# TensorE takes over every transpose of a sliding-window attention block

### What is the reference?

```python
x = x + 0.5 * ffn(layernorm(x))            # top-2 of 8 LoRA experts, rank 16
x = x + attn(layernorm(x))
x = x + 0.5 * ffn(layernorm(x))

def attn(h):
    q, k, v = split_heads(h @ wq), split_heads(h @ wk), split_heads(h @ wv)
    q, k = rotary(q), rotary(k)            # halves: x1*cos - x2*sin, x2*cos + x1*sin
    s = where((k_pos > q_pos - 1024) & (k_pos <= q_pos), q @ k.T * 128 ** -0.5, -big)
    return softmax(s) @ v @ wo
```

### What does the change do?

No DMA transpose is left. K and Q are produced transposed: the weight block is the stationary operand and the rows move, so a unit is 64 matmuls of 128 columns in place of 16 of 512. The rotary step works on that layout, with tables by column that are loaded tile by tile. The normalised rows of the later tiles, all attention outputs and all probabilities go through TensorE transposes against an identity. The transposed probabilities land in bf16 in the slot's own score region and are evicted by ScalarE (even slots) or VectorE (odd slots); the scores of slot n + 2 wait for that eviction, where they waited for the exponential. The third layer norm's rows are transposed in bf16 too. Two of the four Q units of a tile move to the tile's own slots, and the pieces of the output projection are cut anew.

```diff
-    return r % 3 if r < 4 * G else r % 6
+    return r % 3 if r < 4 * G else (0, 1, 2, 5)[r % 4]
...
+def p_by_dve(R, n):
+
+    return n % 2 == 1
...
+def p_evicted(e, K, R, n):
+
+    d = len([m for m in range(n + 1) if p_by_dve(R, m)])
+    if n + 1 > d:
+        e.wait_ge(K.S.p_eva, n + 1 - d)
+    if d:
+        e.wait_ge(K.S.p_evd, d)
...
 def pe_k(e, K, R, t, qd):
...
-    pe_unit(e, K, k_unit(R, t, qd), t, qd, K.w1, 0, NCH)
+    pe_unit_free(e, K, R, r, t)
+    for n in range(4 * NCH):
+        hh, c = divmod(n, NCH)
+        i = e.matmul(K.bank(kv_bank(r), hh * 128, hh * 128 + 128),
+                     K.w(K.w1, qd, c)[:, hh * 128:hh * 128 + 128],
+                     K.unT[t % G][:, c * 128:(c + 1) * 128], start=(c == 0), stop=(c == NCH - 1))
+    i.then_inc(K.S.kv_mm, 1)
...
     for t in range(G, R.NT):
...
+        if t + 1 < R.NT:
+            pe_tu(e, K, R, t + 1, 0)
         for qd in range(1, 4):
             pe_k(e, K, R, t, qd)
+            if qd == 1 and t + 1 < R.NT:
+                pe_tu(e, K, R, t + 1, 1)
+            if qd >= 2 and f + 1 < R.NT:
+                pe_tx(e, K, f + 1, qd - 2)
...
+def pe_q(e, K, R, i, k, c0, c1):
...
-    for c in range(c0, c1):
-        m = e.matmul(K.bank(5 + g % 2), K.unTB[i % 2][:, c * 128:(c + 1) * 128],
-                     K.w(K.w1, k, c), start=(c == 0), stop=(c == NCH - 1))
+    for n in range(c0, c1):
+        hh, c = divmod(n, NCH)
+        m = e.matmul(K.bank(5 + g % 2, hh * 128, hh * 128 + 128),
+                     K.w(K.w1, k, c)[:, hh * 128:hh * 128 + 128],
+                     K.unTB[i % 3][:, c * 128:(c + 1) * 128], start=(c == 0), stop=(c == NCH - 1))
...
 def pe_scores(e, K, R, a, h):
...
     if n >= 2:
-        e.wait_ge(S.a_exp, n - 1)
+        p_evicted(e, K, R, n - 2)
...
 def pe_av(e, K, R, a, pr):
...
-        p_landed(e, K, R, n)
-        if full:
-            e.wait_ge(S.pm, 2 * (masked(R, a) + h + 1))
+        p_evicted(e, K, R, n)
...
+            if full and b == len(kv) - 1:
+                e.wait_ge(S.pm, 2 * (masked(R, a) + h + 1))
...
 def pe_p(e, K, R, n):
...
+    out, p = region(K, n)[:, 0:512].bitcast(BF16), K.p[n % 3]
+    for b in range(len(tile_of(R, n // 8)[2])):
+        m = e.transpose(out[:, b * 128:(b + 1) * 128], p[:, b * 128:(b + 1) * 128], K.id_sb[:])
+    m.then_inc(S.p_mm, 1)
...
+def pe_ot(e, K, R, quad, n):
...
+    out, o = region(K, n + 1)[:, 512:1024].bitcast(BF16), K.o_sb[quad % 3]
+    for b in range(4):
+        m = e.transpose(out[:, b * 128:(b + 1) * 128], o[:, b * 128:(b + 1) * 128], K.id_sb[:])
+    m.then_inc(S.ot_mm, 1)
...
 def pe_phase_b1(e, K, R):
...
             pe_scores(e, K, R, a, h)
-            pe_p(e, K, R, 8 * a + h - 2)
...
+            c0, c1, c2 = ((0, 16, 36), (36, 48, 64))[h % 2]
+            if q:
+                pe_q(e, K, R, a + 1 - h // 4, h // 2, c0, c1)
+            pe_p(e, K, R, 8 * a + h - 1)
+            if h in (3, 5):
+                pe_ot(e, K, R, 2 * a - 2 + h // 5, 8 * a + h)
+            if q:
+                pe_q(e, K, R, a + 1 - h // 4, h // 2, c1, c2)
...
 def dve_p(e, K, R, n):
...
+    e.wait_ge(S.p_mm, n + 1)
+    e.tensor_copy(pT[:, 0:w], region(K, n)[:, 0:512].bitcast(BF16)[:, 0:w]).then_inc(S.p_evd, 1)
...
 def act_p(e, K, R, n):
...
+    e.wait_ge(S.p_mm, n + 1)
+    e.activation(pT[:, 0:w], region(K, n)[:, 0:512].bitcast(BF16)[:, 0:w],
+                 AF.Copy).then_inc(S.p_eva, 1)
...
-def sp_t(e, out, in_, nb, sem):
-    e.dma_start_transpose(out=out.rearrange("p (c q) -> p c q", c=nb), in_=in_).then_inc(sem, 16)
```

More of the change, by code:

```diff
@@ L28 @@
 PTW = 1152
+KTB = 11
 MAXT, MAXQ = 22, 18
@@ L153, in __init__ @@
         tab = sb("tab", [128, 2 * MAXT * 64], BF16)
-        self.c2_sb = tab[:, 0:MAXT * 64]
-        self.s2_sb = tab[:, MAXT * 64:2 * MAXT * 64]
+        self.kt = [tab[:, 256 * j:256 * j + 256] for j in range(KTB)]
         self.cu = [tab[:, 2048 + 128 * j:2176 + 128 * j] for j in range(2)]
@@ L186, in __init__ @@
         self.yl += [v(1024 * j, 1024).bitcast(F32) for j in range(4)]
-        self.unTB = [v(10240 + 2048 * j, 2048) for j in range(2)]
-        self.oT = self.unTB
+        self.unTB = [v(10240, 2048), v(12288, 2048), self.xu[1][:, 1024:2048].bitcast(BF16)]
+        self.oT = self.unTB[0:2]
         self.qT = [v(14336 + 1024 * j, 1024) for j in range(2)]
-        self.q_sb = [v(16384 + 512 * j, 512) for j in range(4)]
+        self.q_sb = [v(16384 + 512 * j, 512) for j in range(2)]
+        self.qt = [v(9984, 256), v(17408, 256), v(17664, 256)]
         self.x3 = v(16384, 2048)
@@ L446, in last_use @@
     return ph * R.NQ + min(t + 8, R.NT - 1) - R.OFF
[L449 to L513, removed]
+def p_by_dve(R, n):
[6 more added lines that the diff above has]
+        e.wait_ge(K.S.p_evd, d)
 def o_left(e, K, quad):
-    e.wait_ge(K.o_t[quad % 3], 16 * (quad // 3 + 1))
+    e.wait_ge(K.S.ot_ev, quad + 1)
 def pe_gate(e, K, F, bank, xnT):
@@ L545, in pe_gate_a @@
     e.wait_ge(S.ld_ga, 16)
[L546 to L551, removed]
+    e.wait_ge(S.x_ev, 4 * tx(f) + 4)
+    if f < G and f >= 1:
+        e.wait_ge(S.g_ch, f)
+    if f >= G:
         e.wait_ge(S.y_add, 4 * f)
@@ L626, in pe_v @@
         e.wait_ge(K.ld_wv[qd], 64)
-    pe_unit(e, K, v_unit(R, t, qd), t, qd, K.w2, c0, c1)
+    r = v_unit(R, t, qd)
+    if c0 == 0:
+        pe_unit_free(e, K, R, r, t)
+    for c in range(c0, c1):
+        i = e.matmul(K.bank(kv_bank(r)), K.unT[t % G][:, c * 128:(c + 1) * 128], K.w(K.w2, qd, c),
+                     start=(c == 0), stop=(c == NCH - 1))
+    if c1 == NCH:
+        i.then_inc(K.S.kv_mm, 1)
 def pe_phase_a(e, K, R):
@@ L672, in pe_phase_a @@
             pe_v(e, K, R, t, qd)
+    for half in range(2):
+        pe_tx(e, K, G, half)
     for qd in range(4):
@@ L684, in pe_phase_a @@
                 pe_ya(e, K, f, 3)
+            if qd == 1 and t in (0, 1):
+                pe_tx(e, K, G + 1, t)
+            if qd == 3 and t in (1, 2):
+                pe_tu(e, K, R, G, t - 1)
+            if qd == 3 and t in (3, 4):
+                pe_tx(e, K, G + 2, t - 3)
     for t in range(G, R.NT):
@@ L705, in pe_phase_a, with q_order, q_left @@
             pe_v(e, K, R, t, qd)
-def pe_q(e, K, i, k, c0, c1):
+def q_order(R, i, k):
+    if k < 2:
+        return 4 * i - 2 + k if i else k
+    return 4 * i + k + 2 if i < R.NQ - 1 else 4 * i + k
+def q_left(R, j):
+    return q_order(R, max(i for i in range(R.NQ) if i % 3 == j), 3) + 1
+def pe_q(e, K, R, i, k, c0, c1):
     S = K.S
-    g = 4 * i + k
+    g = q_order(R, i, k)
     if c0 == 0:
@@ L732, in region, with beside_p @@
     return K.ps[:, (n % 2) * 1024:(n % 2) * 1024 + 1024]
+def beside_p(K, R, j, n):
+    c0 = 512 if j < R.NQ - 1 else 0
+    return region(K, n + 1)[:, c0:1024]
 def pe_scores(e, K, R, a, h):
@@ L763, in pe_scores @@
         e.wait_ge(S.c_ev, R.NT + j + 1)
+    if h in (4, 6) and 2 * a - 2 + h // 6 >= 0:
+        e.wait_ge(S.ot_ev, 2 * a - 1 + h // 6)
     q = K.qT[a % 2][:, h * 128:(h + 1) * 128]
@@ L819, in pe_p @@
     S = K.S
-    if n not in tp_slots(R):
+    if not 0 <= n < 16 * R.NQ:
         return
[L822 to L825, removed]
     e.wait_ge(S.a_exp, n + 1)
[L827 to L839, removed]
+    out, p = region(K, n)[:, 0:512].bitcast(BF16), K.p[n % 3]
[3 more added lines that the diff above has]
+def pe_ot(e, K, R, quad, n):
+    S = K.S
+    if quad < 0:
+        return
+    e.wait_ge(S.av_ev, quad + 1)
+    region_free(e, K, R, n)
+    out, o = region(K, n + 1)[:, 512:1024].bitcast(BF16), K.o_sb[quad % 3]
+    for b in range(4):
+        m = e.transpose(out[:, b * 128:(b + 1) * 128], o[:, b * 128:(b + 1) * 128], K.id_sb[:])
+    m.then_inc(S.ot_mm, 1)
 def pe_phase_b1(e, K, R):
@@ L846, in pe_phase_b1 @@
     e.wait_ge(S.y_add, 4 * R.NT)
-    for k in range(4):
-        pe_q(e, K, 0, k, 0, 16)
+    for k in range(2):
+        pe_q(e, K, R, 0, k, 0, 64)
     for a in range(R.NQ):
@@ L898, in pe_x3 @@
     region_free(e, K, R, n)
+    out = region(K, n + 1)[:, 512:1024].bitcast(BF16)
     for c in range(8):
-        m = e.matmul(region(K, n + 1)[:, c * 128:(c + 1) * 128],
-                     K.x3[:, (8 * x + c) * 128:(8 * x + c + 1) * 128], K.id_sb[:],
-                     start=True, stop=True)
+        x3 = K.x3[:, (8 * x + c) * 128:(8 * x + c + 1) * 128]
+        if j < R.NQ - 1:
+            m = e.transpose(out[:, c * 128:(c + 1) * 128], x3, K.id_sb[:])
+        else:
+            m = e.matmul(region(K, n + 1)[:, c * 128:(c + 1) * 128], x3, K.id_sb[:],
+                         start=True, stop=True)
     m.then_inc(S.x3_mm, 1)
@@ L910, in pe_gate_b @@
     e.wait_ge(S.x3_ev, 2 * j + 2)
-    out = region(K, n + 1)[:, 0:GAW]
+    out = beside_p(K, R, j, n)[:, 0:GAW]
     for c in range(NCH):
@@ L936, in pe_c_b @@
     e.wait_ge(S.g_ch, R.NT + j + 1)
-    e.matmul(region(K, n + 1)[:, 0:128], K.ch[:], K.id_sb[:],
+    e.matmul(beside_p(K, R, j, n)[:, 0:128], K.ch[:], K.id_sb[:],
              start=True, stop=True).then_inc(S.c_mm, 1)
```

(146 more changed lines are left out.)

297 lines of the change are left out of this document (106 added, 191 removed).

### What did one profiled run look like?

How to read it: one execution, slowest core, us unless ns; L and a number is a source line. 1 busy time by engine, 2 the same in 40 slices (tenths; PEclk the granted TensorE clock), 3 DMA queues, 4 the chain that set the end, 5 groups by cost and what they waited for, 6 DMA issues and landing times.

```text
span 1541.1 us, 31365 instructions; the slowest of 8 cores (1490.1 to 1541.1 us)
## 1 busy us (share of the span) xinstructions
PE 1393.8 (90%) x8916; PEld 728.5 (47%) x8916; DVE 911.5 (59%) x1871; ACT 663.7 (43%) x1437; POOL 390.9 (25%) x767
## 2 busy tenths in 40 slices
PE   4799999999999999989999899867989999999996
PEld 2444444444444444444555455443545555555553
DVE  6733655555446522545567677743566777777764
ACT  3421212221222133445555555563566565665642
POOL 6000002212222122111124444461111233433330
PEclk9999999999999999999999999977999999999998
DMA  9999779999989588588999999997899999999983
GB/s 206 208 198 206 149 168 155 186 154 173 173 178 193 147 249 306 130 157 166 180 188 195 187 192 186 198 238 183 153 195 202 199 198 196 205 194 207 192 174 109
DMA packets 496046, 287.92 MB, mean 187 GB/s; under 512 B 421424, under 2 KB 451120, under 8 KB 493568
## 3 DMA queue, kind: packets, MB, share of 16 engines
q1 hardware_dynamic: 443152, 175.04, 61.0%
q0 software_dynamic: 52720, 110.78, 31.8%
HBM read 155.34 MB, written 65.60 MB: 143 GB/s over the span
## 4 chain that ended last, share of the span: by engine, by line
PE 38%; SPq 20%; DMA 20%; issue 8%; DVE 7%; ACT 5%; POOL 1%; DVEq 0%; ACTq 0%; POOLq 0%
PE ps_all L612 23%; SPq L2001 19%; DMA work<-work 11%; PE ps_all L882 6%; DMA y<-work 4%; DMA xu<-x_ext 2%; PE ps_all L720 2%; PE ps_all L773 1%; PE ps_all L809 1%; DVE stat L1009 1%; PE ps_all L539 1%; DMA work<-xu 1%; ACT work L1548 1%; ACT work L1633 1%; DVE work L1121 1%
## 5 line engine op out<-in xcount | busy, mean ns | idle before, releaser
L612 PE MATMUL ps_all<-w,work 128*128 128x512 bf16 x2304 | 515.1, 381 | 4.6 <-ACT work L1439 4.6
L1238 DVE TENSOR_REDUCE nm<-ps_all 128x1 f32<-128x1024 f32 (+7 forms) x288 | 292.2, 1016 | 140.8 <-PE ps_all L784 123.0
L612 PEld LDWEIGHTS ps_all<-w,work 128*128 128x128 bf16 x2304 | 224.5, 98 | 275.1 <-issue 13.7
L1548 ACT ACTIVATE work<-ps_all,nm 128x1024 bf16<-128x1024 f32 (+7 forms) x226 | 216.3, 957 | 209.9 <-DVE nm L1238 189.4
L882 PE MATMUL ps_all<-w,work 128*128 128x512 bf16 x1152 | 284.6, 382 | 16.1 <-DVE work L1121 8.7
L720 PE MATMUL ps_all<-w,work 128*128 128x512 bf16 x1152 | 270.7, 379 | 1.3 <-ACT work L1431 1.3
L809 PE MATMUL ps_all<-w,work 128*128 128x128 bf16 x1856 | 137.4, 220 | 40.0 <-POOL work L1852 23.7
L882 PEld LDWEIGHTS ps_all<-w,work 128*128 128x128 bf16 x1152 | 106.7, 98 | 123.0 <-issue 25.0
L1009 DVE BATCH_NORM_STATS2 stat<-xu 128x6 f32<-128x512 f32 x192 | 128.6, 690 | 57.0 <-DMA xu<-x_ext 43.4
L720 PEld LDWEIGHTS ps_all<-w,work 128*128 128x128 bf16 x1152 | 106.7, 98 | 113.4 <-issue 2.1
L773 PE MATMUL ps_all<-w,work 128*128 128x512 bf16 (+3 forms) x520 | 139.2, 346 | 17.0 <-ACT work L1633 7.7
(11 more groups left out here) (106 smaller groups left out, 1414.5 us busy)
## 6 DMA issues: line engine op xcount, KB each, us to landing
tab<-x_ext SPq DMA_DIRECT2D x72, 256.0 KB, 5.0
y<-work POOLq DMA_DIRECT2D x64, 256.0 KB, 5.2
xu<-x_ext SPq DMA_DIRECT2D x15, 1024.0 KB, 7.5
xu<-wq SPq DMA_DIRECT2D x13, 1024.0 KB, 8.9
work<-unT_s SPq DMA_DIRECT2D x18, 512.0 KB, 5.6
w<-kT_s POOLq DMA_DIRECT2D x36, 256.0 KB, 5.0
w<-v_s POOLq DMA_DIRECT2D x36, 256.0 KB, 4.3
w<-wv POOLq DMA_DIRECT2D x16, 512.0 KB, 51.5
```

Of the source, the lines that this page charges most:

```text
L612: i = e.matmul(K.bank(kv_bank(r)), K.unT[t % G][:, c * 128:(c + 1) * 128], K.w(w, qd, c), start=(c == 0), stop=(c == NCH - 1))
L1238: e.reduce_max(K.nm[:, n % 4:n % 4 + 1], reg[:, 0:128 * len(kv)], axis=AX, negate=True).then_inc(S.a_max, 1)
L1548: e.activation(p[:, 0:w], K.ps[:, (n % 2) * 1024:(n % 2) * 1024 + w], AF.Exp, bias=K.nm[:, n % 4:n % 4 + 1], accum_out=K.sums[:, n % 16:n ...
```

### How fast was the old version?

| what | value |
|---|---|
| time, median of 3 runs | 1540.33 us (1529.54 to 1550.82) |
| profiled execution | 1542.67 us, span 1541.1 us |
| spans of the even cores, of the odd cores | 1525.7 to 1541.1, 1490.1 to 1498.0 us |
| busy: TensorE, VectorE, ScalarE, GpSimd | 1393.8, 911.5, 663.7, 390.9 us |
| DMA packets, under 512 B of them | 496046, 421424 |
| TensorE busy in tenths, 40 slices | 4799999999999999989999899867989999999996 |
| its granted clock, same slices | 9999999999999999999999999977999999999998 |
| maximum of 1024 scores on VectorE (line 1238) | 1016 ns each |
| exponential of 1024 scores on ScalarE (line 1548) | 957 ns each |

### Did it help?

New time over old: 1.0825, so slower.

The changed kernel takes 1667.68 us (1665.16 us the fastest) against 1540.33: 1.0825 times as long, 95% interval 1.0703 to 1.0947. It is slower, as forecast, and 2.7 us above the range. All eight cores now end within 8.4 us of each other, 1657.7 to 1666.1 us; before, the odd ones ended some 40 us ahead of the even ones.

The account below looks back on a forecast made before the run. TensorE, busy 1393.8 of 1541 us, was taken to bound the kernel nearly everywhere. 1541 plus 160 of added work less 85 that comes back gave about 1615 us, range 1565 to 1665, with 0.78 for slower by over 2%.

Parts of the forecast that it names:

- What came back: Whole kernel: 35 us of waits behind the transposes, part of other idle time and of hidden drains, about 85 us.
- The price of a matmul: On TensorE: 0.056 us for each matmul of 128 columns with a fresh weight, 0.216 for one of 512 columns.
- together about 160 us: Added on TensorE: K and Q about 20 us, probabilities 100, normalised rows 23, attention outputs 16.
- now with a further eviction in it: Start and turn from B1 to B2: stay bound by a chain, with one more eviction before a score region is free; no size.
- VectorE and ScalarE have room: Whole kernel: these two engines get the added evictions but have room for them; no time was added.
- The strongest way to the other side: If idle time and hidden drains stem from the transposes, some 150 us return: about 1545 us; within 2% had chance 0.15.

### Why was the prediction right in its direction and wrong in its size?

**The direction and its cause were right.** The forecast said that TensorE, busy for 1394 of 1541 us, is the limit, and that moving the transposes to it costs more than the DMA transposes did. The main cause of the result is shown on one even core (core 2) by two steps. With plain copies of the same bytes in place of the DMA transposes, and nothing put on TensorE, the kernel before takes 1462.6 us there instead of 1536.9. The changed kernel takes 1666.1, so the work put on TensorE and the waits that came with it cost 203.5 us, and what it replaces had cost 74. By the ratio of the slowest cores' times the DMA transposes had cost 85 us.

**What came back was rightly sized, in part by luck.** The forecast took 85 us off, 35 of them for waits that its rows put down to the DMA transposes; the other 50 were an estimate with no row behind it. Measured were 74 to 85 us. Only half of it lay in B1 (heads 0 to 7); the rest came from phase A (norms, K and V), the turn from B1 to B2, and B2 (heads 8 to 15 and the output projection). There TensorE's rows named little of it: 9.7 us of waits for DMA transposes at the output projection, and 6.1 at the turn for GpSimd's mask, which waits for them. The page before did hold a sign of it that the forecast passed over. In the chain that ended last, SyncE's queue has 20%, nearly all of it issuing DMA transposes; with plain copies its share is 0%. Shares by engine (SPq is that queue), before and with plain copies, and the issuing instruction (ns: least, median, most):

```profile
PE 38%; SPq 20%; DMA 20%; issue 8%; DVE 7%; ACT 5%; POOL 1%; DVEq 0%; ACTq 0%; POOLq 0%
PE 77%; issue 8%; DVE 8%; ACT 5%; DMA 1%; DVEq 0%; another core or an unknown queue 0%; ACTq 0%; POOL 0%; POOLq 0%; SPq 0%
```

```profile
L2001 SPq DMA_TRANSPOSE work<-work x456: 1093/1231/11005, 115.2 to 1494.1; - x152
L2001 SPq DMA_DIRECT2D work<-work x456: 464/465/2286, 117.0 to 1419.8; - x152
```

No run separates the longer issuing from the longer transfer. The Trainium skill says in "Advanced Engine Details and Errata", section X-Bar Transpose (TRN2), that transpose DMAs are as fast as regular ones. The runs here disagree: the same bytes as plain copies made the kernel 5.5% faster, with 161998 packets in place of 496046.

**The price of a matmul was right.** The forecast took 0.056 us for a 128-column matmul with a fresh weight. In the trace after, eight transposes take 0.45 us. As dead work in the kernel with plain copies, 856 transposes lengthened B1 by 48.8 us, 0.057 each. K and Q by 64 small matmuls cost 14 us more than by 16 wide ones when tried alone (24 by the ratios to the kernel before), where 20 was forecast. The Trainium skill gives about 81 ns for a sustained 128-column matmul and about 56 ns for an isolated one ("TensorE: Matmul & The Clock Gate", section Back-to-back issue gap). The trace agrees with the second, though its matmuls come one behind the other.

**The step that failed is the sum of what is added, "together about 160 us".** It measured 203.5 us on core 2, because it counted only the instructions' own time and set the waits that come with them to nothing. From plain copies to the changed kernel, A grew by 45 us where 33 had been counted, B1 and the turn together by 86 where 67 had, B2 by 72 where 59 had. All waits in TensorE's rows sum to 101 us in the changed kernel and to 74 with plain copies, so these rows hold 27 of the 43 us. Where they lie:

- In A the new work has the price that was counted, tile by tile. The gate matmuls of the expert block start 31.76 us after those of the tile before, and 29.49 with plain copies (start, length, line): 2.27 more for 32 transposes and four units of K, where 2.35 was counted.

```profile
446.30 1.11 PE L464 MATMUL ps_all<-gA_sb,work 128*128 128x136 bf16 x16
478.06 1.11 PE L464 MATMUL ps_all<-gA_sb,work 128*128 128x136 bf16 x16
```

```profile
416.92 1.11 PE L526 MATMUL ps_all<-gA_sb,work 128*128 128x136 bf16 x16
446.41 1.11 PE L526 MATMUL ps_all<-gA_sb,work 128*128 128x136 bf16 x16
```

  What goes beyond it is in part a wait at the last tile, whose transposes stand 4.2 us for VectorE's layer norm; the 64 matmuls behind them take 5.87 us instead of 3.74. The waits of A sum to 49.9 us, 43.0 with plain copies.

```profile
558.42 1.01 PE L507 MATMUL ps_all<-id_sb,work 128*128 128x128 bf16 x8 [4.18 <-DVE work L1012]
559.22 5.87 PE L554 MATMUL ps_all<-work,w 128*128 128x128 bf16 x64
```

- At the start of B1, with two Q units ahead of them where there were four, the first scores wait 5.5 us for the rotary step on VectorE (L1127). Through B1, TensorE also pauses some 0.18 us in every pair of full slots. In the rows below, 20 small Q matmuls at 0.056 us are done at 1057.54, VectorE's eviction ends at 1057.57, and the scores that wait for it start at 1057.72. This happens 36 times and is worth some 7 us (an estimate from such rows). Hardly any of it is in the rows of waits, because the chain's shown length reaches past its work. With evictions of 128 columns the pause is gone, and B1 is 8.6 us shorter.

```profile
PE ps_all L762 <- DVE work L1127: 5.5, 1, 5.5
```

```profile
1056.42 1.28 PE L690 MATMUL ps_all<-work,w 128*128 128x128 bf16 x20
1056.89 0.68 DVE L1261 COPY work<-ps_all 128x1024 bf16<-128x1024 bf16 x1
1057.72 0.59 PE L752 MATMUL ps_all<-w,work 128*128 128x512 bf16 x3
```

- In B2, transposes stand in TensorE's program and wait there for the exponential, which the DMA queue had done in its place. With the transposes as dead work in the kernel with plain copies, that alone was 33.1 us of waits. The changed kernel, which has ScalarE's work in another order, shows 11.9 us there, and 8.8 us of scores that wait for VectorE's eviction:

```profile
PE ps_all L804 <- ACT work L1569: 11.9, 16, 1.4
PE ps_all L752 <- DVE work L1261: 8.8, 17, 0.9
```

  All waits of B2 sum to 22.5 us, 10.6 with plain copies.

- The turn takes 58.0 us, and 43.5 with plain copies, but 7.1 of the difference are two Q units that moved there. The forecast named its chain, "now with a further eviction in it", and gave that eviction no time. Scores do wait there for evictions that VectorE runs after the next slot's maximum (7.4 us, 6 times), yet all waits of the turn sum to 14.1 us against 12.6: one wait took the place of others.

**"VectorE and ScalarE have room" was true of their shares and not of their order.** VectorE is busy for 63% of the span, and yet TensorE waited for its eviction 25 times, and some 36 times more in the pauses of B1. Cutting all evictions to 128 of at most 1024 columns gave back 12 us, leaving out 1568 transposes 50 us of the 88 that they cost by their own time, and both 71: just beneath TensorE's work lies a chain from scores over maximum and exponential to the freed region. The waits and pauses that are shown make up 34 of the 43 us; the rest stays open, and so does how much of the turn's share is the clock, which is 0.75 there and 0.83 with plain copies.

**The strongest way to the other side,** that some 150 us come back and the time ends near 1545 us, did not come: 74 to 85 us came back, and the new work cost more than forecast.

### What carries over to other kernels?

When work moves to the engine that is the limit, price its instructions by the rows, but also ask what each of them waits for in that engine's program: a transpose in a DMA queue waits for its input beside TensorE, and the same transpose on TensorE makes everything behind it wait. To learn what a removed part had cost, put something in its place that keeps the order and the bytes but not the suspected cost, before and apart from what replaces it; here this split a net 127 us into 74 to 85 us won and over 200 lost. A buffer that is now freed one step later, behind an engine that has another job first, is a term of the sum even where that engine is idle a third of the time. And look for pauses too short for the rows of waits: compare where a chain should end, by its count and the price of one, with the start of what follows.

### What did the runs show of the hardware that was not expected?

DMA transposes weighed on a kernel that hardly seemed to wait for them. Replaced by plain copies of the same bytes, the share of time in which the DMA engines were busy fell from 0.92 to 0.60 in B1, the median time of their issuing instruction on SyncE from 1231 to 465 ns, the median landing of a copy from SBUF to SBUF from 4.5 us (transposes) to under 3 (those of 128 and 256 KB), and the span by 74 us on core 2. And TensorE runs 128-column matmuls with a fresh weight each at 0.056 us, within 4% of a quarter of a 512-column one (0.054), with weight loads busy for 389 of 423.5 us in B1 after the change.
